# Gates, a projection, decay sums and the decayed state moved inside one tile of a gated delta-rule kernel

## The chip, the cores and the metric

The kernel runs on one core of a Trainium2 chip. The metric is device time in microseconds (us) of one execution. Engines are written as in the profile: PE (TensorE matmul), PEld (its weight loads), DVE (VectorE), ACT (ScalarE), POOL (GpSimd), SP (SyncE, which here issues DMAs).

## The reference, cut to what matters

```python
xn  = layernorm(x)                                  # x: 4 x 2048 tokens x 256
q,k = silu(short_conv(xn @ Wq)), silu(short_conv(xn @ Wk))   # 8 heads of 128, 4 taps
v   = silu(short_conv(xn @ Wv))                     # 8 heads of 64
beta, g = sigmoid(xn @ Wb), -exp(A_log) * softplus(xn @ Wa + dt_bias)
# per token: S *= exp(g); u = (v - k.S) * beta; S += k u; o = q.S      (gated delta rule)
o   = rmsnorm(o) * norm_w * silu(xn @ Wg)           # Wg gives the "gates"
out = x + o @ Wo + moe_top2(xn)                     # 8 experts, ReLU, hidden 512
```

## The kernel before, in words

There are three stages one behind the other: norm and routing, the experts, and the attention, which begins at about 780 us of the profile and which alone the change touches. The four sequences are the four *lanes*: a chunk is 32 tokens of each lane (128 rows), a tile is four chunks, c = 0 to 3, and there are 16 tiles. In the code `m` is the tile whose state is scanned and `f = m + 1` the next one, whose inputs are made beside it.

Each engine has its own written-out order; engines meet only at semaphores. `wait(engine, name, n)` blocks that engine's whole queue until the event has been counted n times.

The order on PE has two parts. `scan(m, par, f)` runs the four chunks: `read_keys` (k.S), `solve` (L1069), `read_queries` (q.S, L1057), `apply_state` in two halves (L1085), `apply_scores`, `turn` (L1108) and `out` (L1117) of earlier chunks, and after each chunk one projection of the next tile. `project(f, 0)`, called P0 below, stands ahead of `solve(m, 0)`. `after_keys(f, par, m)` then does what is left for the next tile: `keys` (L1008, 256 small matmuls), the projections P4 to P9 (L967, P4 and P5 values, P6 to P9 queries), the four gates (`project_gate`, L979), `tokens` (L1037, transposed keys), `values`, `norms`, and `queries` (L1018, 256 small matmuls).

A projection's result goes through ACT (`tap3`, L1216, the last tap), then DVE (`taps`, six operations at L1376 and a small head fix at L1382), then ACT again (`silu`, L1229). The banks pA and pC hold one projection each; P6 waits for the taps of pair 4, P7 for those of pair 5, and so on. On DVE, `invert` runs a chain of 60 dependent small operations (L1447, L1449), ends in the transposition of Y (L1451), and fills the time between them with the entries of `others()`: the taps of pairs 4 to 9, `values`, `out`, the first `read` and `residual`. `scale_out` (L1509, L1513) makes O3 from O. `apply_state` on DVE is L1476.

On POOL, `read` (L1669) makes the decayed state Sd of a chunk in two halves, `factor` (L1683, L1686) the RMS factor `fo` for which `scale_out` waits, `decay_sums` (L1656) the input of `decays`, and `key_halo` small products for the head fix.

The transposed tokens `xt` have one buffer. SP loads the next tile's (`load_columns`, L906) once all ten projections and all four gates of this tile are done, and P0 of the next tile waits for it:

```python
wait(sp, "proj_ready", PAIRS * m)
wait(sp, "gate_ready", GROUP * m)
sp.dma_start(xt[:, :, :], ...)
```

On ACT, at `scan`'s chunk 0, `tap3(f, 0)` stands ahead of `spread(m, 0)` (L1279), which copies the solved W out of PSUM and thereby starts the chain of the first chunk.

Of the kernel before, what the change touches and what calls it, by code (L numbers as in the profile page):

```python
# [20 lines left out]
GROUP = 4  # L21
GT = GROUP * P
D = 256
DC = D // P
# [729 lines left out]
def attention(nc, keep, dims, loaded_params, NPARAM, xf, xnT_d, yg_d, stat_d, of):  # L754
# [11 lines left out]
    with ExitStack() as ctx:  # L766
# [115 lines left out]

        def turned(c):

            return pC[:, 1, :] if c + 1 < GROUP else pD
# [58 lines left out]
        def _(pe):  # L944
# [25 lines left out]
            def project_gate(m, c):  # L970
                if c == 0:
                    wait(pe, "oT_done", GROUP * m)
                elif c == 1:
                    wait(pe, "fin_done", GROUP * m)
                else:
                    wait(pe, "gate_done", GROUP * m + c - 1)
                for d in range(DC):
                    for l in range(LANES):
                        last = MM(token_bank(c)[lane_rows(l), :], xt[:, d, xt_cols(l, c)], wg[:, d, :], start=(d == 0), stop=(d == DC - 1),  # L979
                                  tile_position=(0, CT * l))  # L980
                last.then_inc(s["gate_ready"], 1)
# [40 lines left out]
            def values(m, c):  # L1022
                n = GROUP * m + c
                wait(pe, "silu_done", PAIRS * m + KP + VP)
                if c < 2:
                    wait(pe, "gate_done", GROUP * m + 3 + c)
# [25 lines left out]
            def read_queries(m, c):  # L1052
                n = GROUP * m + c
                wait(pe, "oT_done", n - 1)
                for h in range(H):
                    for l in range(LANES):
                        last = MM(pC[lane_rows(l), 1, DV * h:DV * h + DV], qT[:, h, lane_cols(l, c)], S[:, l, DV * h:DV * h + DV],  # L1057
                                  start=True, stop=True, tile_position=(0, CT * l))
                last.then_inc(s["s_read"], 1)
# [60 lines left out]
            def after_keys(f, par, m):  # L1120
# [3 lines left out]
                project(f, 4)  # L1124
# [7 lines left out]
                tokens(f, par, 0, 0)  # L1132
                project_gate(f, 1)
                tokens(f, par, 0, 1)
                project(f, 6)
                project_gate(f, 2)
                tokens(f, par, 1, 0)
                project(f, 7)
                project_gate(f, 3)
                tokens(f, par, 1, 1)  # L1140
                project(f, 8)
                values(f, 0)
                values(f, 1)
                norms(f, 0)
                project(f, 9)
                values(f, 2)
                values(f, 3)
                norms(f, 1)
                read_keys(f, par, 0)
                norms(f, 2)  # L1150
                queries(f, par, 0)
                queries(f, par, 1)

            def first():
                project(0, 0)
                decays(0, 0)
                project(0, 1)
                decays(0, 1)
                project(0, 2)
                project(0, 3)  # L1160
                after_keys(0, 0, None)

            def scan(m, par, f):
                more = f is not None
                for c in range(GROUP):
# [14 lines left out]
                    if more and c in (0, 3):  # L1180
                        decays(f, c // 3)
                    apply_state(m, c, 0)
                    apply_scores(m, par, c)
                    if c in (1, 2):
                        tokens(m, par, c + 1, 1)
# [3 lines left out]
                    if more and c < 3:  # L1189
                        project(f, c + 1)  # L1190
# [10 lines left out]
        def _(act):  # L1201
# [36 lines left out]
            def silu_gate(m, c):  # L1238
                wait(act, "gate_ready", GROUP * m + c + 1)
                wait(act, "o3_done", GROUP * m)  # L1240
                A(gate[:, c, :], token_bank(c), ACT.Silu).then_inc(s["gate_done"], 1)
# [46 lines left out]
            def after_keys(f, par, m):  # L1288
# [6 lines left out]
                silu_gate(f, 1)  # L1295
                tokens(f, par, 0, 1)
                silu(f, par, 4)
                tap3(f, par, 6)
                silu_gate(f, 2)
                tokens(f, par, 1, 0)  # L1300
                silu(f, par, 5)
                tap3(f, par, 7)
                silu_gate(f, 3)
                tokens(f, par, 1, 1)
                silu(f, par, 6)
                squares(f, par, 6)
                tap3(f, par, 8)
                silu(f, par, 7)
# [3 lines left out]
                squares(f, par, 8)  # L1312
                silu(f, par, 9)
                squares(f, par, 9)

# [13 lines left out]
            def scan(m, par, f):  # L1329
                more = f is not None  # L1330
                other = 1 - par
                for c in range(GROUP):
# [7 lines left out]
                    if more and c in (0, 3):  # L1340
                        decays(f, other, c // 3)
# [6 lines left out]
                    if more:  # L1348
                        silu(f, other, c)
                if more:  # L1350
# [7 lines left out]
        def _(dve):  # L1358
# [162 lines left out]
            def after_keys(f, par, m):  # L1521

                if m is not None:
                    scale_out(m, 3)
                keys(f, par, 0)
                keys(f, par, 1)

                def others():
# [3 lines left out]
                    yield from taps(f, par, 4)  # L1532
# [62 lines left out]
        def _(pool):  # L1595
# [92 lines left out]
            def after_keys(f, par, more):  # L1688
                read(f, par, 0, 0)
                read(f, par, 0, 1)  # L1690
# [5 lines left out]
            def first():  # L1696
# [3 lines left out]
                decay_sums(0, 0, 1)  # L1700
                after_keys(0, 0, True)

            def scan(m, par, f, last):
                more = f is not None
                for c in range(GROUP):
                    if more and c == 0:
                        decay_sums(f, 1 - par, 0)
                    if c < 3:
                        read(m, par, c + 1, 0)
                    squares(m, c)  # L1710
                    if c < 3:
                        read(m, par, c + 1, 1)
                    factor(m, c)
# [32 lines left out]
```

## Time and profile before

| | us |
|---|---|
| median of three runs | 2886.49 (2883.82 to 2887.98) |
| profiled execution, its own time | 2876.93 |
| its span, first to last instruction | 2874.0 |
| PE busy | 2317.7 (81%) |
| DVE busy | 2058.5 (72%) |
| ACT busy | 1257.2 (44%) |
| POOL busy | 1155.0 (40%) |
| mean granted clock of PE | 0.937 of full |

The profile shows one execution. Its own time, 2876.93 us, is 2.9 us more than its span. In the attention stage a stretch of 126 us repeats for each tile; windows 126 us wide had PE busy for 100.8 to 105.0 us and DVE for 106.4 to 110.3 us. Rows are read as: start in us, length in us, engine, line, operation, output<-inputs, shape, count, and in brackets the idle time of the engine ahead of it with what ended that idle time.

### The profile page before, as it was taken

How to read it: one execution, taken by the hardware profiler on the slowest of the kernel's cores; microseconds unless marked ns; L12 is line 12 of the kernel's file. 1: busy time of each engine (PE TensorE's matmuls, PEld its weight loads, DVE VectorE, ACT ScalarE, POOL GpSimd, SP SyncE). 2: the span in 40 equal slices, each digit the busy share in tenths (PEclk: the TensorE clock that was granted, in tenths of full speed). 3: DMA queues.
4: the chain of work that ended last, by engine and by line, in shares of the span. 5: the costliest groups of instructions: out<-in, count | busy, mean ns of one | idle time of the engine just before them, and what ended most of it. 6: DMA issues, size and time to landing. Idle time of an engine off the chain costs nothing.

```text
span 2874.0 us, 93085 instructions
## 1 busy us (share of the span) xinstructions
PE 2317.7 (81%) x36510; PEld 1694.6 (59%) x36542; DVE 2058.5 (72%) x3917; ACT 1257.2 (44%) x3093; POOL 1155.0 (40%) x1152
## 2 busy tenths in 40 slices
PE   4635999999767887878797787879788787878776
PEld 4534999999625564646555464655546464655546
DVE  6662232222258888898988888888988888898885
ACT  0002444443244554545554454555545454555442
POOL 3773444444422433435243342524233342524323
PEclk9997999999888998989999999999999899999988
DMA  5563222222200101011010101011010101101010
GB/s 173 196 229 122 73 72 72 73 72 71 65 16 13 38 6 36 6 37 32 11 33 12 39 7 37 12 31 31 13 38 6 37 7 36 32 12 40 6 28 9
DMA packets 105638, 135.00 MB, mean 47 GB/s; under 512 B 39360, under 2 KB 78816, under 8 KB 105056
## 3 DMA queue, kind: packets, MB, share of 16 engines
q0 software_dynamic: 23552, 61.38, 7.2%
q1 hardware_dynamic: 62448, 40.55, 5.4%
q10 hardware_dynamic: 19312, 28.33, 2.8%
q8 instruction: 253, 4.15, 0.6%
q14 instruction: 73, 0.60, 0.1%
HBM read 76.18 MB, written 54.00 MB: 45 GB/s over the span
## 4 chain that ended last, share of the span: by engine, by line
PE 34%; DVE 19%; issue 11%; ACT 6%; POOL 2%; DMA 0%; DVEq 0%; POOLq 0%; SPq 0%; ACTq 0%
PE att_psA L967 11%; DVE att_cv L1376 8%; PE att_psC L967 4%; PE att_psS L1117 4%; PE att_psS L1085 3%; PE att_psS L979 3%; DVE att_lane_t L1447 3%; DVE att_lanes L1449 3%; PE att_psC L1069 2%; PE att_psA L1008 2%; ACT att_W L1279 2%; PE att_psC L1048 2%; ACT att_t L1266 1%; DVE att_cv L1382 1%; PE att_psB L1000 1%
## 5 line engine op out<-in xcount | busy, mean ns | idle before, releaser
L1669 POOL TENSOR_TENSOR att_Sd<-att_S,att_mst 128x1024 f32<-128x1024 f32 x128 | 249.4, 1953 | 689.1 <-DVE att_S L1476 689.1
L1376 DVE SCALAR_TENSOR_TENSOR att_cv<-att_psA,att_cw,att_cv 128x508 f32<-128x508 f32 (+2 forms) x672 | 469.4, 733 | 43.5 <-ACT att_cv L1216 43.4
L967 PE MATMUL att_psA<-att_xt,att_wqkv 128*128 128x512 f32 x896 | 428.1, 622 | 59.1 <-DVE att_cv L1382 43.5
L967 PEld LDWEIGHTS att_psA<-att_xt,att_wqkv 128*128 128x128 f32 x896 | 168.4, 198 | 249.9 <-issue 194.3
L1085 PE MATMUL att_psS<-att_W,att_ktok 128*128 128x128 f32 x2048 | 259.5, 281 | 18.8 <-DVE att_S L1476 11.9
L734 PE MATMUL moe_psHT<-moe_xT,moe_w1s 128*128 128x128 f32 x2176 | 268.2, 277 | 0.0
L1085 PEld LDWEIGHTS att_psS<-att_W,att_ktok 128*128 128x128 f32 x2048 | 246.4, 196 | 36.1 <-issue 22.6
L744 PE MATMUL moe_psY<-moe_w,moe_hT 128*128 x1088 | 258.2, 381 | 0.0
L734 PEld LDWEIGHTS moe_psHT<-moe_xT,moe_w1s 128*128 128x128 f32 x2176 | 256.7, 194 | 0.2
L701 DVE TENSOR_TENSOR moe_y<-moe_psY,moe_b2b 128x256 f32<-128x256 f32 x136 | 57.8, 425 | 273.1 <-PE moe_psY L744 273.1
L1376 DVE SCALAR_TENSOR_TENSOR att_cv<-att_psC,att_cw,att_cv 128x500 f32<-128x500 f32 (+2 forms) x288 | 204.5, 733 | 58.7 <-ACT att_cv L1216 58.7
L675 ACT ACTIVATE moe_hT<-moe_psHT,moe_b1T 128x128 f32<-128x128 f32 x544 | 155.1, 368 | 201.8 <-PE moe_psHT L734 201.8
L1279 ACT ACTIVATE att_W<-att_psC 32x512 f32<-32x512 f32 x256 | 150.5, 588 | 183.1 <-PE att_psC L1069 180.0
L744 PEld LDWEIGHTS moe_psY<-moe_w,moe_hT 128*128 128x128 f32 x1088 | 197.4, 191 | 21.1
L1476 DVE TENSOR_TENSOR att_S<-att_psS,att_Sd 128x1024 f32<-128x1024 f32 x128 | 156.1, 1220 | 70.0 <-PE att_psS L1085 70.0
L638 POOL DMA_DIRECT2D expert_out<-moe_y x136 | 105.2, 774 | 232.2 <-DVE moe_y L701 216.6
L967 PE MATMUL att_psC<-att_xt,att_wqkv 128*128 128x512 f32 x384 | 181.3, 616 | 1.6 <-issue 1.6
L693 DVE COPY moe_w1s<-moe_w 128x1024 f32 x136 | 94.4, 694 | 120.3 <-issue 108.0
L1447 DVE TENSOR_TENSOR att_lane_t<-att_lanes 128x30 f32<-128x30 f32 (+14 forms) x480 | 160.1, 334 | 7.4 <-issue 0.2
L1449 DVE TENSOR_TENSOR att_lanes<-att_lanes,att_lane_t 128x30 f32<-128x30 f32 (+14 forms) x480 | 157.9, 329 | 7.7
L632 POOL DMA_INDIRECT moe_xt<-xn_rows,moe_ids x136 | 132.1, 971 | 73.2 <-issue 40.5
L1266 ACT ACTIVATE att_t<-att_psC,att_mst 128x64 f32<-128x64 f32 x512 | 112.1, 347 | 102.2 <-PE att_psC L1057 102.2
(238 smaller groups left out, 4391.1 us busy)
## 6 DMA issues: line engine op xcount, KB each, us to landing
expert_out<-moe_y POOLq DMA_DIRECT2D x136, 128.0 KB, 2.0
route_x_in<-in_L_attn_x_dram SPq DMA_DIRECT2D x64, 128.0 KB
xn_rows<-route_xn ACTq DMA_DIRECT2D x16, 512.0 KB, 3.7
xn_cols<-route_xnT ACTq DMA_DIRECT2D x16, 512.0 KB, 3.7
moe_w<-in_L_ffn_W_dram ACTq DMA_DIRECT2D x2, 4096.0 KB, 24.2
att_xt<-xn_cols SPq DMA_DIRECT2D x16, 512.0 KB, 4.3
att_xr<-in_L_attn_x_dram SPq DMA_DIRECT2D x64, 128.0 KB
out_dram<-att_xr SPq DMA_DIRECT2D x256, 32.0 KB, 1.7
```

The source lines that it names most:

```text
L675: last = nc.scalar.activation(hT[:, par, c], psHT[par][:, c * P:(c + 1) * P], ACT.Relu, bias=b1T[:, bass.ds(e * HC + c, 1)])
L734: last = nc.tensor.matmul(psHT[par][:, c * P:(c + 1) * P], w1s[:, par, d, c * P:(c + 1) * P], xT[:, par, d], start=(d == 0), stop=(d == DC ...
L744: last = nc.tensor.matmul(psY[par][:, 0:D], hT[:, par, c], w2[:, bass.ds(e, 1), c].rearrange("p o n -> p (o n)"), start=(c == 0), stop=(c ...
L967: last = MM(pair_bank(j)[:, h, :], wqkv[:, c, (2 * j + h) * P:(2 * j + h + 1) * P], xt[:, c, :], start=(c == 0), stop=(c == DC - 1))
L1085: last = MM(pS[:, h // 4, 2 * DV * (h % 4):2 * DV * (h % 4) + 2 * DV], ktok[:, c % 2, h, :], W[:, h, 2 * two:2 * two + 2, :], start=True, ...
L1266: last = A(t2[:, DV * h:DV * h + DV], pC[:, 1, DV * h:DV * h + DV], ACT.Copy, scale=mst[:, par, c, 2, h:h + 1])
L1279: last = A(W[r, :, l, :], heads(pC[r, 0, :]), ACT.Copy)
L1376: V.scalar_tensor_tensor(out=late, in0=by_lane(src[:, h, :])[:, :, 0:LT - d], scalar=cw[:, 2 * j + h, TAPS - 1 - d:TAPS - d], in1=late, op ...
L1447: link(V.tensor_tensor(tmp, lanes[:, j + 1:32, j:j + 1].to_broadcast([P, 31 - j, j]), lanes[:, j:j + 1, 0:j].to_broadcast([P, 31 - j, j]), ...
L1449: link(V.tensor_tensor(lanes[:, j + 1:32, 0:j], lanes[:, j + 1:32, 0:j], tmp, op=ALU.add))
L1476: V.tensor_tensor(new, pS[:, :, :].rearrange("p b (h l v) -> p (b h) l v", l=2, v=DV), old, op=ALU.add).then_inc(s["s_done" if two else "s ...
L1669: G.tensor_tensor(new, old, bc(mst[:, par, c, 4 + 2 * two:6 + 2 * two, :], 3, DV), op=ALU.mult).then_inc(s["sd_done" if two else "sd_half" ...
```

## The change

What it does, engine by engine:

- PE: P4 moves from behind `keys` to the end of chunk 3. `decays(f, 0)` moves behind `apply_scores` of chunk 0, and `decays(f, 1)` behind `turn` of chunk 3. The gates, which stood at P6 to P8, now stand: 0 as before, 1 behind P6, 2 behind the first `read_keys`, 3 behind `queries` as the last thing of `after_keys`. `values(0)`, `values(1)` go ahead of P8.
- Gates 2 and 3 go into the bank pC[:, 1] (`gate_bank`) and no longer into pD and pE. `read_queries` of chunk 0 now waits for all four gates' `silu_gate`.
- ACT: `decays(f, 1)` goes behind `silu(f, 3)`, the gates' activations move with the gates.
- DVE: the first two of the six tap operations of pair 4 go between `scale_out(m, 3)` and `keys`.
- POOL: the next tile's first decayed state (`read(f, ..., 0)`, two halves) moves from behind `factor(m, 3)` into chunk 3, its second half between `squares` and `factor`.

```diff
@@ PE
+        def gate_bank(c):
+            return token_bank(c) if c < 2 else pC[:, 1, :]
...
                 elif c == 1:
                     wait(pe, "fin_done", GROUP * m)
+                elif c == 2:
+                    wait(pe, "taps_done", PAIRS * (m + 1) - 1)
                 else:
-                    wait(pe, "gate_done", GROUP * m + c - 1)
+                    wait(pe, "gate_done", GROUP * m + 3)
...
             def read_queries(m, c):
                 wait(pe, "oT_done", n - 1)
+                if c == 0:
+                    wait(pe, "gate_done", GROUP * (m + 1))
@@ PE after_keys
                 keys(f, par, 0)
                 keys(f, par, 1)
-                project(f, 4)
...
                 project_gate(f, 0)
                 tokens(f, par, 0, 0)
+                project(f, 6)
+                tokens(f, par, 0, 1)
                 project_gate(f, 1)
-                tokens(f, par, 0, 1)
-                project(f, 6)
-                project_gate(f, 2)
+                project(f, 7)
                 tokens(f, par, 1, 0)
-                project(f, 7)
-                project_gate(f, 3)
-                tokens(f, par, 1, 1)
-                project(f, 8)
                 values(f, 0)
                 values(f, 1)
+                project(f, 8)
+                tokens(f, par, 1, 1)
                 norms(f, 0)
-                project(f, 9)
                 values(f, 2)
                 values(f, 3)
+                project(f, 9)
                 norms(f, 1)
                 read_keys(f, par, 0)
+                project_gate(f, 2)
                 norms(f, 2)
                 queries(f, par, 0)
                 queries(f, par, 1)
+                project_gate(f, 3)
@@ PE scan
-                    if more and c in (0, 3):
-                        decays(f, c // 3)
                     apply_state(m, c, 0)
                     apply_scores(m, par, c)
+                    if more and c == 0:
+                        decays(f, 0)
...
                     if c:
                         turn(m, c - 1)
-                    if more and c < 3:
+                    if more and c == 3:
+                        decays(f, 1)
+                    if more:
                         project(f, c + 1)
@@ DVE after_keys
+                values_first = taps(f, par, 4)
                 if m is not None:
                     scale_out(m, 3)
+                for _ in range(2):
+                    next(values_first)
                 keys(f, par, 0)
@@ POOL scan
                     if c < 3:
                         read(m, par, c + 1, 0)
+                    elif more:
+                        read(f, 1 - par, 0, 0)
                     squares(m, c)
                     if c < 3:
                         read(m, par, c + 1, 1)
+                    elif more:
+                        read(f, 1 - par, 0, 1)
                     factor(m, c)
```

## Rows read from the trace of the kernel before

**Rows 1.** Timeline of DVE around the change from one tile to the next.

```profile
1967.32 1.23 DVE L1476 TENSOR_TENSOR att_S<-att_psS,att_Sd 128x1024 f32<-128x1024 f32 x1 [0.68 <-PE att_psS L1085]
1975.78 2.38 DVE L1509 TENSOR_TENSOR att_O<-att_O,att_fo 128x512 f32<-128x512 f32 x1 [1.53 <-POOL att_fo L1686]
...
2000.14 1.40 DVE L1376 SCALAR_TENSOR_TENSOR att_cv<-att_psC,att_cw,att_cv 128x508 f32<-128x508 f32 x2 [3.73 <-ACT att_cv L1216]
...
2006.02 0.75 DVE L1376 SCALAR_TENSOR_TENSOR att_cv<-att_psA,att_cw,att_cv 128x508 f32<-128x508 f32 x1 [0.86 <-ACT att_cv L1216]
...
2039.27 1.92 DVE L1451 STREAM_TRANSPOSE att_Y<-att_lanes 128x1024 f32<-128x1024 f32 x1
...
2049.04 1.02 DVE L1382 TENSOR_TENSOR att_cv<-att_cv,att_corr 128x24 f32<-128x24 f32 x1
...
2062.29 1.23 DVE L1476 TENSOR_TENSOR att_S<-att_psS,att_Sd 128x1024 f32<-128x1024 f32 x1 [1.71 <-PE att_psS L1085]
```

**Rows 2.** Timeline of PE in the same stretch, chunk 3 to P9.

```profile
1964.15 1.12 PE L1000 MATMUL att_psB<-att_qg,tri_gt 128*128 128x512 f32 x2
...
1970.55 0.60 PE L1108 MATMUL att_psC<-ident,att_O 128*128 128x128 f32 x4
1974.30 3.13 PE L1008 MATMUL att_psA<-att_kT 128*32 128x32 f32 x226 [3.15 <-ACT att_kT L1229]
...
1979.38 3.70 PE L967 MATMUL att_psC<-att_xt,att_wqkv 128*128 128x512 f32 x8
1982.92 1.89 PE L1117 MATMUL att_psS<-att_wo,att_oT 128*128 128x256 f32 x8
...
1985.09 3.60 PE L967 MATMUL att_psA<-att_xt,att_wqkv 128*128 128x512 f32 x8
...
1990.34 1.92 PE L979 MATMUL att_psS<-att_wg,att_xt 128*32 128x512 f32 x16
1992.20 0.66 PE L1037 MATMUL att_psB<-ident,att_kT 128*128 128x128 f32 x4
...
2001.00 3.60 PE L967 MATMUL att_psA<-att_xt,att_wqkv 128*128 128x512 f32 x8
...
2011.86 3.70 PE L967 MATMUL att_psA<-att_xt,att_wqkv 128*128 128x512 f32 x8
```

**Rows 3.** Timeline of PE: queries to the first solve; last row, a cold projection at the start.

```profile
2027.42 2.90 PE L1018 MATMUL att_psS<-att_qT,att_kT 128*32 128x32 f32 x200 [5.91 <-ACT att_qT L1229]
...
2032.83 1.91 PE L1057 MATMUL att_psC<-att_S,att_qT 128*32 128x64 f32 x63
...
2035.89 3.70 PE L967 MATMUL att_psA<-att_xt,att_wqkv 128*128 128x512 f32 x8
2041.34 1.10 PE L1069 MATMUL att_psC<-att_R,att_Y 32*32 32x64 f32 x64 [1.75 <-DVE att_Y L1451]
...
796.79 6.70 PE L967 MATMUL att_psA<-att_xt,att_wqkv 128*128 128x512 f32 x8 [5.22 <-DVE att_cv L1382]
```

**Rows 4.** Windows of 3.5 us behind queries: busy time, then PEclk, DMA share, GB/s.

```profile
1015.10:1018.60 3.50, 2.51 (x77) 2.13 (x69) 3.16 (x10) 0.50 (x3) 0.00 (x0) 0.50 0.03 5
...
1396.00:1399.50 3.50, 1.57 (x81) 1.17 (x70) 3.18 (x10) 1.74 (x8) 0.00 (x0) 1.00 0.02 5
...
2670.40:2673.90 3.50, 3.18 (x105) 2.60 (x95) 3.18 (x10) 1.44 (x8) 0.00 (x0) 0.58 0.02 5
```

**Rows 5.** Timeline of ACT, in chunk 3 and in the next tile's chunk 0.

```profile
1965.68 1.28 ACT L1247 ACT_TABLE_LOAD   x1
...
2042.50 2.40 ACT L1279 ACTIVATE att_W<-att_psC 32x512 f32<-32x512 f32 x4 [1.52 <-PE att_psC L1069]
```

**Rows 6.** Timeline of POOL, the factor of chunk 1.

```profile
2070.07 1.89 POOL L1686 TENSOR_TENSOR att_fo<-att_f,att_mhalf 128x8 f32<-128x8 f32 x1
```

**Rows 7.** The load of xt: its issue on SP's queue, and issue to landing of all 16.

```profile
2015.59 0.55 SPq L906 DMA_DIRECT2D att_xt<-xn_cols  x1
...
DMA to landing us min/median/max: 3.9/4.3/4.6
```

More of the change, by code:

```diff
@@ L974, in project_gate @@
                     wait(pe, "fin_done", GROUP * m)
+                elif c == 2:
+                    wait(pe, "taps_done", PAIRS * (m + 1) - 1)
                 else:
-                    wait(pe, "gate_done", GROUP * m + c - 1)
+                    wait(pe, "gate_done", GROUP * m + 3)
                 for d in range(DC):
                     for l in range(LANES):
-                        last = MM(token_bank(c)[lane_rows(l), :], xt[:, d, xt_cols(l, c)], wg[:, d, :], start=(d == 0), stop=(d == DC - 1),
+                        last = MM(gate_bank(c)[lane_rows(l), :], xt[:, d, xt_cols(l, c)], wg[:, d, :], start=(d == 0), stop=(d == DC - 1),
                                   tile_position=(0, CT * l))
@@ L1025, in values @@
                 if c < 2:
-                    wait(pe, "gate_done", GROUP * m + 3 + c)
+                    wait(pe, "gate_done", GROUP * m + 1 + c)
                 else:
@@ L1160, in first @@
                 project(0, 3)
+                project(0, 4)
                 after_keys(0, 0, None)
@@ L1240, in silu_gate @@
                 wait(act, "o3_done", GROUP * m)
-                A(gate[:, c, :], token_bank(c), ACT.Silu).then_inc(s["gate_done"], 1)
+                A(gate[:, c, :], gate_bank(c), ACT.Silu).then_inc(s["gate_done"], 1)
             def decays(m, par, cp):
@@ L1294, in after_keys @@
                 tokens(f, par, 0, 0)
-                silu_gate(f, 1)
-                tokens(f, par, 0, 1)
                 silu(f, par, 4)
                 tap3(f, par, 6)
-                silu_gate(f, 2)
-                tokens(f, par, 1, 0)
+                tokens(f, par, 0, 1)
+                silu_gate(f, 1)
                 silu(f, par, 5)
                 tap3(f, par, 7)
-                silu_gate(f, 3)
-                tokens(f, par, 1, 1)
+                tokens(f, par, 1, 0)
                 silu(f, par, 6)
@@ L1307, in after_keys @@
                 tap3(f, par, 8)
+                tokens(f, par, 1, 1)
                 silu(f, par, 7)
@@ L1312, in after_keys @@
                 squares(f, par, 8)
+                silu_gate(f, 2)
                 silu(f, par, 9)
                 squares(f, par, 9)
+                silu_gate(f, 3)
             def first():
@@ L1339, in scan @@
                         tokens(m, par, c + 1, 0)
-                    if more and c in (0, 3):
-                        decays(f, other, c // 3)
+                    if more and c == 0:
+                        decays(f, other, 0)
                     if c:
@@ L1349, in scan @@
                         silu(f, other, c)
+                    if more and c == 3:
+                        decays(f, other, 1)
                 if more:
@@ L1531, in others @@
                         yield
-                    yield from taps(f, par, 4)
+                    yield from values_first
                     if m is not None:
@@ L1688, in after_keys @@
             def after_keys(f, par, more):
-                read(f, par, 0, 0)
-                read(f, par, 0, 1)
                 if more:
@@ L1700, in first @@
                 decay_sums(0, 0, 1)
+                read(0, 0, 0, 0)
+                read(0, 0, 0, 1)
                 after_keys(0, 0, True)
```

## The prediction

> **What bounds the kernel now.** On the page PE (81% busy) and DVE (72%) lead, but no share tells which of them sets the end, so I read the chain of waits over one tile (the one whose next-tile work starts near 1974 us) and then the timeline of each engine there. A tile costs 126 us, and the bound changes twice in it. (a) From the end of chunk 3 to P7, PE is the bound. It idles 3.15 us for the last key activation, then works without a break from 1974.30 to the end of P7 at 2004.54 [rows 2], and DVE, which only takes up what PE projected, stands still for 3.73 us before pair 6 and 0.86 us before pair 7 [rows 1]. The same two idle times stand in all 15 next-tile stretches, at 3.13 to 4.10 and 0.85 to 0.86 us. (b) From 2006.02 to Y, ready at 2041.19, DVE is busy throughout [rows 1]; PE even idles 5.91 us before `queries` [rows 3]. (c) In the scan the two alternate in a chain.
>
> So the gates moved out of (a) are worth their PE time, and whatever is put between `queries` and `solve` is free only up to the slack there. That slack is small: P0 starts at 2035.89, takes 3.70, and `solve` starts 1.75 us later, for Y [rows 3]. In 7 of 14 tiles P0 runs longer (up to 5.40 us) or starts later, and `solve` follows it with 0 to 0.2 us of idle time.
>
> **Part 1, the chain up to P7 (gain).** When can P4 start? `decays(f,1)` (1.12 us, [rows 2]) leaves the place before chunk 3's first state half; DVE waited 0.68 us there for PE [rows 1], so the chain moves forward by 0.65. `turn` of chunk 2 then ends at 1971.15 - 0.65 = 1970.5 [rows 2], the decays follow to 1971.6, and the bank pC is free, because t2 no longer stands behind ACT's exp table load of 1.28 us [rows 5]. P4 starts at 1971.5 in what was idle time. From there by distances of starts in [rows 2]: P4 3.54, keys 5.08 (1974.30 to 1979.38), out and turn 2.17, P5 and out 5.25, gate 1.86, tokens 0.58, P6 3.54, tokens 0.58, gate 1.86, P7 3.54: together 28.0, so P7 ends at 1999.5 instead of 2004.54. DVE took pair 7 up 1.48 us behind P7 (2004.54 to 2006.02, through ACT), so now at 2001.0: **5.0 us earlier**.
>
> Is DVE itself ready by then? It loses stalls of 3.73 + 0.86 and does two tap operations (1.40, [rows 1]) before the keys; by my count it would reach pair 6 at about 1994.4 and the result of P6 at 1995.2, then pair 7 at 2000.3: both still short waits for PE, so PE keeps the bound. POOL's second Sd half now stands before the factor. In chunk 1, which has that order, `fo` ends 9.67 us behind the start of the first state half (2062.29 to 2071.96, [rows 1, 6]); in chunk 3 that gives 1966.65 + 9.67 = 1976.3 instead of 1975.7. But `scale_out`'s first operation needed 2.38 us beside the Sd products [rows 1], where some 0.7 is its length elsewhere; beside the small halo products I expect 1 us in all. It ends near 1978.8 and the taps near 1980.1, while `keys` on PE end at 1980.2, so neither costs. If both went wrong the cost would be at most 1.5 us a tile; I take 0.
>
> From pair 7 on DVE's work is what it was, but two filler operations fewer have been passed, so 1.3 more chain links (0.4 us each) stand behind the last taps: Y comes 4.5 us earlier, `queries` can start 5.0 us earlier.
>
> `decays(f,0)` behind `apply_scores` delays chunk 0's second state half on PE by up to 0.7 us, but DVE is at its head fix until 2050.06 [rows 1]: 0, between 0 and 1.12. ACT's table loads stay two pairs a tile.
>
> **Part 2, the wait that is added (loss).** With gate 3 last, `xt` of the next tile is loaded only behind `queries` and gate 3, where before it was issued at 2015.59, right behind P9 (start 2011.86, length 3.70), 20 us ahead of P0 [rows 2, 7]. P0 waits for it, and behind P0 stand PE's `solve`, and on ACT `tap3(f,0)` and then `spread`. SP's queue also holds the statistics load behind it; POOL's decay sums, the only user then, have 8 us to spare. Counted from the start of `queries`:
> - queries, with their break in the middle: 5.41 (2027.42 to 2032.83, [rows 3]).
> - gate 3: 1.86 at full clock. The windows of 3.5 us there show a granted clock of 0.50 to 0.65 in 11 of 14 tiles and 1.00 in three, mean 0.64 [rows 4]; 1.86 / 0.64 = 2.9. Ends at 8.3.
> - SP's issue 0.2, landing 4.3 (3.9 to 4.6) [rows 7]: 12.8. `read_queries` and `norms` (1.91 at half clock plus 1.1) fit inside.
> - P0: 3.6 at full clock, 3.70 to 5.40 over 14 tiles; I take 4.0. Ends at 16.8.
> - `spread` needs tap3 behind P0, 1.45 us (2039.6 to 2041.0, as ACT's tap3 follows): it starts at 18.25.
>
> Before, `spread` started at 2042.50, 15.1 behind `queries` [rows 3, 5], on average over the tiles 15.2. Loss: 18.25 - 15.2 = **3.05 us**. Bounds: gate warm, landing 3.9, P0 3.6, short queries (4.9): 15.9, a loss of 0.7; gate cold 3.7, landing 4.6, P0 as slow as the 6.70 of [rows 3]: 22.1, a loss of 6.9.
>
> The Trainium skill ("TensorE: Matmul & The Clock Gate", HAM oscillation — how this bites in real kernels) warns that matmuls behind a DMA wait start each time at the half clock. By it P0 would take 6.7 and not 4.0, and the time would be that of the second rival below; whether it bites here depends on how much of the wait `read_queries` and `norms` fill.
>
> The same skill ("DMA: Bandwidth & Descriptors", Anatomy of one DMA) puts a transfer at a fixed 2.0 us and its bytes at 436 GB/s. As an estimate that is 3.2 us for these 512 KB where the rows have 4.3, and would make the loss 1.1 smaller.
>
> **Sum.** Per tile -5.0 + 3.05 = -1.95. Fourteen tiles: -27. The last tile has no P0 behind it, so it gains what Y gains, -4.5. The first has shorter stalls (2.4 and 0.5) but P4 lands wholly in idle time: about -4 + 3, so -1. Together -33 us on the profiled execution, 2876.93 to 2844. That run lies 9.6 us under the median of the runs shown; the same difference off 2886.49 gives 2853.5.
>
> **Rivals.**
> 1. *The load comes cheap* (chance 0.13): gate 3 runs warm and P0 too; loss near 0.9 us a tile, -4.1 x 14 - 6 = -63: 2823. For it: three tiles of 14 have the full clock there. Against: eleven do not.
> 2. *The single xt buffer takes over, cold* (0.14): P0 at the half clock behind the wait. It decides from the point where the loss passes 5.0 us, which is P0's end at 18.75. With gate 3.4 and P0 6.7 it ends at 20.0, loss 6.3, +1.3 x 14 - 5 = +13: **2900, slower**. For it: the clock is already low in 11 of 14 tiles when gate 3 starts [rows 4]. Against: gate, reads and norms fill all but about 2 us, and before P0 ran cold from end to end in no tile.
> 3. *No change* (0.09): the gain is 1 us smaller (POOL's products do hold up `scale_out`) and the loss 1 larger; -5 us and less: 2884.
> 4. *The forecast* (0.64): net -1 to -3 a tile, 2838 to 2868.
>
> Faster: 0.64 + 0.13 = 0.77. A measurement of this kernel can tell 0.2% (6 us) from no change: within it 0.08, slower 0.15. The range holds the forecast and part of both sides: 2828 to 2888; the forecast's own range is 2838 to 2868.
>
> **What would show it.** Part 1: in the profile after, P4 at L967 before the keys with little idle time, DVE's stalls before pairs 6 and 7 below 1.5 us, P4's start to P7's end 28 us. Part 2: the issue at L906 behind the last L979 row, a PE idle time before P0 ended by the DMA (none before), `solve` directly behind P0 and DVE idle before chunk 0's first taps; from start of `queries` to `spread` 18.2 us where it was 15.2. Were the tile's period to fall by 4 us or more, part 2 is wrong; were it not to fall though DVE's stalls are gone, rival 2 is right.

## The result and the profile after

The changed kernel takes 2816.11 us (median of 8 runs, 2811.25 to 2822.69) beside 2884.48 us before (8 runs, 2881.49 to 2889.96): ratio 0.9759, 95% interval 0.9747 to 0.9772, 68 us less. I forecast 33 us less, in a range from 2828 to 2888. The sign was right, the size is half of what came, and the time lies outside the range. The profiled execution took 2816.26 us (span 2814.6), 60.7 less than that of before; the rest of the 68 is that the profiled run of before lay 7.6 below its median.

From the page after: busy time, granted clock in tenths, the chain that ended last, and the row of the projections into pA (name and count, busy us, mean ns, idle ahead of it, what ended most of that).

```profile
PE 2296.0 (82%) x36510; PEld 1668.7 (59%) x36542; DVE 2042.3 (73%) x3917; ACT 1249.6 (44%) x3093; POOL 1153.4 (41%) x1152
...
PEclk9997999999979999999999999999999999999998
...
PE 27%; DVE 18%; issue 14%; ACT 6%; POOL 3%; DMA 2%; DVEq 0%; POOLq 0%; SPq 0%; ACTq 0%
...
L971 PE MATMUL att_psA<-att_xt,att_wqkv 128*128 128x512 f32 x896 | 431.2, 626 | 85.2 <-DMA att_xt<-xn_cols 34.2
```

Every engine has as many instructions as before (PE 36510, DVE 3917, ACT 3093, POOL 1152), yet PE was busy for 22 us less (2317.7 before), at a mean granted clock of 0.955 instead of 0.937. New is the DMA of xt in the chain and 34.2 us of PE idle ahead of P0 that this DMA ended: the wait that part 2 of the prediction had added is there. The busy shares do not say where 68 us went; the stretch from one tile to the next does. PE from chunk 3 to P7, which answers to [rows 2]:

```profile
1936.22 2.02 PE L1093 MATMUL att_psS<-att_W,att_ktok 128*128 128x128 f32 x16 [0.39 <-DVE att_S L1488]
1938.08 0.60 PE L1116 MATMUL att_psC<-ident,att_O 128*128 128x128 f32 x4
1938.52 1.02 PE L1006 MATMUL att_psB<-att_qg,tri_gt 128*128 128x512 f32 x2
1939.59 3.60 PE L971 MATMUL att_psC<-att_xt,att_wqkv 128*128 128x512 f32 x8
1943.12 2.02 PE L1014 MATMUL att_psA<-att_kT 128*32 128x32 f32 x213
1947.11 0.58 PE L1014 MATMUL att_psA<-att_kT 128*32 128x32 f32 x43 [1.97 <-issue]
1947.62 2.00 PE L1125 MATMUL att_psS<-att_wo,att_oT 128*128 128x256 f32 x8
...
1963.46 3.70 PE L971 MATMUL att_psA<-att_xt,att_wqkv 128*128 128x512 f32 x8
```

P4 follows turn and decays without a gap, the keys follow P4, and P7 (the last row) ends at 1967.0, its length taken as the 3.54 us of the forecast: 27.4 us from P4's start, where I had 28.0. The 3.15 us of idle time ahead of the keys are gone. DVE, which answers to [rows 1]:

```profile
1944.54 0.84 DVE L1521 TENSOR_TENSOR att_O<-att_O,att_fo 128x512 f32<-128x512 f32 x1 [1.53 <-POOL att_fo L1701]
1945.41 0.69 DVE L1525 TENSOR_TENSOR att_O<-att_O,att_gate 128x512 f32<-128x512 f32 x1
1946.02 1.39 DVE L1388 SCALAR_TENSOR_TENSOR att_cv<-att_psC,att_cw,att_cv 128x508 f32<-128x508 f32 x2
1947.33 1.28 DVE L1427 TENSOR_TENSOR att_Y<-att_psA,att_AT 128x512 f32<-128x512 f32 x2
...
1962.66 0.75 DVE L1388 SCALAR_TENSOR_TENSOR att_cv<-att_psC,att_cw,att_cv 128x508 f32<-128x508 f32 x1 [1.02 <-ACT att_cv L1226]
...
1968.58 0.75 DVE L1388 SCALAR_TENSOR_TENSOR att_cv<-att_psA,att_cw,att_cv 128x508 f32<-128x508 f32 x1 [0.54 <-ACT att_cv L1226]
```

The stalls ahead of pairs 6 and 7 are 1.02 and 0.54 us here, from 3.73 and 0.86 (over the 14 tiles 1.0 to 1.95, and 0.54). `scale_out` takes 0.84 and 0.69 us instead of 2.38 for its first operation. The stretch from the queries to solve answers to [rows 3]:

```profile
1989.01 3.09 PE L1024 MATMUL att_psS<-att_qT,att_kT 128*32 128x32 f32 x212 [5.03 <-ACT att_qT L1239]
...
1994.29 3.58 PE L985 MATMUL att_psC<-att_wg,att_xt 128*32 128x512 f32 x14
1998.66 1.10 PE L1065 MATMUL att_psC<-att_S,att_qT 128*32 128x64 f32 x64 [0.79 <-ACT att_gate L1251]
1999.55 0.65 PE L996 MATMUL att_psB<-att_sq,att_sel 128*32 128x128 f32 x16
2002.68 3.70 PE L971 MATMUL att_psA<-att_xt,att_wqkv 128*128 128x512 f32 x8 [2.48 <-DMA att_xt<-xn_cols]
2006.31 1.10 PE L1077 MATMUL att_psC<-att_R,att_Y 32*32 32x64 f32 x64
...
1136.91 5.40 PE L971 MATMUL att_psA<-att_xt,att_wqkv 128*128 128x512 f32 x8 [4.08 <-DMA att_xt<-xn_cols]
...
2001.60 1.94 DVE L1463 STREAM_TRANSPOSE att_Y<-att_lanes 128x1024 f32<-128x1024 f32 x1
```

Gate 3 runs slowly (3.58 us), P0 then waits 2.48 us for the DMA (15 such waits, 1.74 to 4.08 us), and `solve` starts as P0 ends, 17.3 us behind the queries, though Y was there at 14.5 (the last row, of DVE). The row ahead of it is P0 in the tile with the longest wait.

To see where time went in every run, I read five marks in each tile from the timelines and took means over the same 14 tiles: **a** start of queries to `spread` of chunk 0, **b** to `spread` of chunk 1, **c** to that of chunk 3, **d** to DVE's first tap of pair 7, **e** to the next queries. The columns come from one profiled execution of each kernel, in microseconds, with the median time of all its runs beside:

```
kernel                     a      b      c      d      e     tile    median
before                   15.37  15.73  31.70  43.15  21.32  127.28   2884.5
after                    18.11  15.24  32.40  37.68  20.44  123.88   2816.1
after_again              18.43  15.24  31.88  38.15  20.44  124.14   2815.4
gates_old                16.12  16.24  31.73  40.45  20.84  125.39   2845.4
p4_back                  17.97  15.24  32.31  38.87  21.14  125.53   2841.1
taps_back                17.86  15.24  31.99  37.64  21.14  123.88   2815.6
pool_read_back           18.61  15.24  32.16  38.56  20.47  125.04   2820.5
decays1_back             18.24  15.24  31.91  38.48  20.45  124.33   2825.7
gate3_early              16.97  16.66  32.01  38.05  20.45  124.13   2819.5
gate3_early_sums_late    16.12  16.23  31.91  38.57  20.45  123.27   2808.3
g3_early_warm            19.19  15.26  31.92  38.17  20.46  124.99   2825.5
g3_early_p0_held         16.69  15.25  32.05  38.00  20.45  122.45   2798.0
xt2_sums_late            16.05  15.78  32.03  38.13  20.44  122.42   2791.5
before_warm              18.80  15.26  31.98  43.49  21.36  130.87   2925.2
```

In the profiled pair the tile fell by 3.40 us, which is 47.6 over 14 tiles; another 9.6 us went ahead of the second tile's queries, 2.2 behind the last ones. "after" and "after_again" are the same kernel: their c and d differ by half a microsecond in opposite directions, because single long PE gaps marked "issue" fall elsewhere, while c and d together agree within 0.05 and a differs by 0.3. So c and d are read together here (before 74.85, after 70.08), and a difference of 0.3 in a says nothing. The row of pool_read_back comes from its slowest execution (2835.3, its median is 2820.5).

### The profile page after: what moved, and what is told of

Read it like the earlier page. It is cut to its first block, busy times and chain, and to the rows that moved or that the text cites. A ratio compares the mean times of both kernels' runs of the same rounds, so it can differ in the third digit from the quotient of the medians.

```text
span 2814.6 us, 93101 instructions
## 1 busy us (share of the span) xinstructions
PE 2296.0 (82%) x36510; PEld 1668.7 (59%) x36542; DVE 2042.3 (73%) x3917; ACT 1249.6 (44%) x3093; POOL 1153.4 (41%) x1152
## 4 chain that ended last, share of the span: by engine, by line
PE 27%; DVE 18%; issue 14%; ACT 6%; POOL 3%; DMA 2%; DVEq 0%; POOLq 0%; SPq 0%; ACTq 0%
DVE att_cv L1388 11%; PE att_psA L971 8%; PE att_psS L1125 4%; PE att_psC L971 3%; PE att_psS L1093 2%; PE att_psS L1024 2%; DMA att_xt<-xn_cols 2%; ACT att_W L1289 2%; PE att_psC L985 2%; PE att_psC L1054 1%; DVE att_vr L1421 1%; ACT att_t L1276 1%; ACT att_cv L1226 1%; PE att_psA L1014 1%; DVE att_cv L1394 1%
## 5 line engine op out<-in xcount | busy, mean ns | idle before, releaser
L971 PE MATMUL att_psA<-att_xt,att_wqkv 128*128 128x512 f32 x896 | 431.2, 626 | 85.2 <-DMA att_xt<-xn_cols 34.2
L1684 POOL TENSOR_TENSOR att_Sd<-att_S,att_mst 128x1024 f32<-128x1024 f32 x128 | 243.4, 1902 | 541.1 <-DVE att_S L1488 541.1
L1093 PEld LDWEIGHTS att_psS<-att_W,att_ktok 128*128 128x128 f32 x2048 | 244.2, 195 | 49.3 <-ACT att_W L1289 34.2
L1671 POOL TENSOR_TENSOR att_qg<-tri_q,att_mst 128x512 f32<-128x512 f32 x32 | 33.3, 1040 | 528.9 <-DMA att_mst<-token_stats 525.4
L1488 DVE TENSOR_TENSOR att_S<-att_psS,att_Sd 128x1024 f32<-128x1024 f32 x128 | 155.9, 1218 | 60.7 <-PE att_psS L1093 60.7
L1224 ACT ACTIVATE att_tails<-att_psA 128x24 f32<-128x24 f32 x112 | 21.3, 190 | 345.2 <-PE att_psA L971 345.2
L971 PE MATMUL att_psC<-att_xt,att_wqkv 128*128 128x512 f32 x384 | 172.7, 593 | 0.8
```

The costliest lines, as they stand in the source:

```text
L971: last = MM(pair_bank(j)[:, h, :], wqkv[:, c, (2 * j + h) * P:(2 * j + h + 1) * P], xt[:, c, :], start=(c == 0), stop=(c == DC - 1))
L1093: last = MM(pS[:, h // 4, 2 * DV * (h % 4):2 * DV * (h % 4) + 2 * DV], ktok[:, c % 2, h, :], W[:, h, 2 * two:2 * two + 2, :], start=True, ...
L1488: V.tensor_tensor(new, pS[:, :, :].rearrange("p b (h l v) -> p (b h) l v", l=2, v=DV), old, op=ALU.add).then_inc(s["s_done" if two else "s ...
L1684: G.tensor_tensor(new, old, bc(mst[:, par, c, 4 + 2 * two:6 + 2 * two, :], 3, DV), op=ALU.mult).then_inc(s["sd_done" if two else "sd_half" ...
```

## The experiments

**First set: which part carries what.** Each takes one part of the change back.

All but the gates. Their order, banks and waits are the old ones, and so are the places of `tokens`, `values`, P8 and P9 among them (PE's order, shortened):

```diff
-                project_gate(f, 0); tokens; project(f, 6); tokens; project_gate(f, 1); project(f, 7) ...
-                project_gate(f, 2) behind read_keys, project_gate(f, 3) behind queries
+                project_gate(f, 0); tokens; project_gate(f, 1); tokens; project(f, 6)
+                project_gate(f, 2); tokens; project(f, 7); project_gate(f, 3); tokens ...
```

> All of the change except the gates: their order, banks and waits are those of the kernel before. Theory A: P7 ends one gate and one token group later (2.4 us), and the wait for xt is gone (2.7 us), so the two cancel: 2816 within 10, ratio 0.973 to 0.979; P0 waits for no DMA and DVE's stalls ahead of pairs 6 and 7 are together about 3.5 us. Rival: the gates carry most of the gain of the whole change: 2845 or more, ratio 0.986 or more.

Measured: 2845.4 us, ratio 0.9857 (0.9828 to 0.9887). DVE's first taps of pairs 6 and 7 in the tile near 1980 us:

```profile
1982.88 0.75 DVE L1384 SCALAR_TENSOR_TENSOR att_cv<-att_psC,att_cw,att_cv 128x508 f32<-128x508 f32 x1 [3.51 <-ACT att_cv L1222]
1988.76 0.75 DVE L1384 SCALAR_TENSOR_TENSOR att_cv<-att_psA,att_cw,att_cv 128x508 f32<-128x508 f32 x1 [0.49 <-ACT att_cv L1222]
...
2003.27 1.00 DVE L1457 TENSOR_TENSOR att_lanes<-att_lanes,att_lane_t 128x234 f32<-128x234 f32 x1
...
2002.97 1.04 POOL L1667 TENSOR_TENSOR att_qg<-tri_q,att_mst 128x512 f32<-128x512 f32 x1 [17.47 <-DMA att_mst<-token_stats]
```

The stalls are nearly as expected (3.5 and 0.5 us, where I had 3.5 for both together), but the time is the rival's: the gates are worth 29 us (2816.1 beside 2845.4), not 0. In the table the late gates pay 2.0 us in a, not 2.7, and win 2.1 in c and d together, 0.4 in e, and **1.0 in b**, where nothing was changed. That last number I had no reason for. The table's 1.5 us a tile are 21 us over 14 tiles; 6 more went ahead of the second tile's queries, and the profiled run of gates_old lay 2 us below its median. The last two rows belong to e: POOL's decay sums run beside one step (a link) of DVE's chain, which takes 1.00 us there and 0.40 elsewhere.

P4 behind the keys, and the two taps with it:

```diff
-                    if more:
+                    if more and c < 3:
                         project(f, c + 1)
...
                 keys(f, par, 1)
+                project(f, 4)
```

> Changed kernel, but projection 4 again behind the keys, and DVE's two taps of pair 4 again behind its keys. My prediction's reading: P4 fills the 3.15 us that PE stood idle ahead of the keys, so its return costs 3.1 us a tile, 47 us (2863, ratio 0.992). Theory A now: with the exp table load behind the last key activation, the keys could start only 0.8 us after P4's present start, so the return costs 0.8 us a tile, 12 us: 2828, ratio 0.980.

Measured: 2841.1, ratio 0.9839 (0.9808 to 0.9871): 26 us, 1.7 a tile, between the two. PE and ACT there:

```profile
1951.36 2.10 PE L1014 MATMUL att_psA<-att_kT 128*32 128x32 f32 x222 [0.65 <-ACT att_kT L1239]
1955.84 0.50 PE L1014 MATMUL att_psA<-att_kT 128*32 128x32 f32 x34 [2.38 <-issue]
1956.28 5.40 PE L971 MATMUL att_psC<-att_xt,att_wqkv 128*128 128x512 f32 x8
```

The idle time ahead of the keys is 0.65 us, as theory A had it, but P4, now behind keys and their gap, takes 5.40 us in this tile and 4.45 in the next instead of 3.60. c and d together are 1.1 and e is 0.7 us longer.

The taps alone:

```diff
-                for _ in range(2):
-                    next(values_first)
                 keys(f, par, 0)
```

> Changed kernel, but DVE's first two taps of pair 4 not ahead of its keys. Theory A: up to pair 7 PE sets the pace and DVE's waits of 1.0 and 0.54 us take the 1.4 us up: at most 0.2 us a tile there. Behind pair 7 two more fillers have been passed, so Y comes 0.4 us earlier relative to the last taps, but the order of links and taps is again the one of before. In all -3 to +6 us (2813 to 2822). Rival: the other order of links and taps is what gave 0.9 us a tile behind pair 7; then +10 to +13 us (2826 to 2829), and the stretch from pair 7 to the queries is 21.3 instead of 20.4 us.

Measured: 2815.6, ratio 0.9756 (0.9736 to 0.9776), no difference. e is 21.14, as the rival said, and yet the time is that of the changed kernel: the queries come 0.7 us later behind pair 7, but a is 0.25 and c and d together are 0.45 us shorter. So 0.7 of the 0.88 us that e fell by from the kernel before to the changed one are an order of links and taps that is worth nothing by itself.

POOL's first decayed state behind the factor again:

```diff
-                    elif more:
-                        read(f, 1 - par, 0, 0)      # and the second half
...
             def after_keys(f, par, more):
+                read(f, par, 0, 0)
+                read(f, par, 0, 1)
```

> Changed kernel, but POOL makes the next tile's first decayed state again behind the factor, beside scale_out. Theory A: scale_out takes 3 us longer (2.4 and 2.3 us instead of 0.84 and 0.69), the keys' products on DVE end 2.5 us later and P5, which waits for them, 1.3 us later; with PE the bound up to P7 that costs 1.3 us a tile, 20 us: 2836, ratio 0.983. Rival (my prediction's reading): scale_out ends ahead of PE's keys anyway, so it costs 0 to 0.5 us a tile: 2816 to 2824.

Measured: 2820.5 (2815.9 to 2835.3), ratio 0.9769 (0.9747 to 0.9791). DVE there:

```profile
1951.67 2.38 DVE L1521 TENSOR_TENSOR att_O<-att_O,att_fo 128x512 f32<-128x512 f32 x1 [1.53 <-POOL att_fo L1701]
1954.08 2.27 DVE L1525 TENSOR_TENSOR att_O<-att_O,att_gate 128x512 f32<-128x512 f32 x1
```

The 3.1 us of slower `scale_out` are back and cost 5 us in all, 0.3 a tile, of the order of the interval: PE's chain covers most of them, as the prediction said.

The second decays ahead of the state update and of t2:

```diff
+                    if more and c == 3:             # PE; the same on ACT, ahead of read
+                        decays(f, 1)
                     apply_state(m, c, 0)
```

> Changed kernel, but the second decays of the next tile again in their old place, ahead of the state update on PE and ahead of t2 on ACT, with the exp table load there. Theory A: P4 waits for ACT's turn instead of PE's decays and starts 0.3 to 0.6 us later, O and with it the factor 1 us later, the key activation later but under P4: 0.6 us a tile, 5 to 12 us: 2821 to 2828. Rival: the whole table load (1.28 us and the exp 0.6) was on the path: 1.9 us a tile, 28 us: 2844.

Measured: 2825.7, ratio 0.979 (0.9764 to 0.9815): 10 us, 0.7 a tile, theory A. Beside these ran the changed kernel itself:

> The changed kernel itself, as the base of the runs beside it: ratio 0.976 to the kernel before; spread 18.1 us behind the queries' start.

Measured: 2815.35, ratio 0.9748 (0.9726 to 0.9771); a is 18.4 us. The parts add up: gates 29, P4 with the taps 25, decays 10, POOL 5, together 69 to 70 beside a whole of 68 to 70. Each of the four is uncertain by 6 to 9 us by its interval, so that the sum fits so closely is partly chance.

**Second set: why the wait for xt costs so little.** Gate 3 into the idle time ahead of the queries:

```diff
                 norms(f, 2)
+                project_gate(f, 3)
                 queries(f, par, 0)
                 queries(f, par, 1)
-                project_gate(f, 3)
```

> Changed kernel, with gate 3 on TensorE ahead of the queries instead of behind them, and its activation ahead of the last query silu. Theory A: the changed kernel loses 2.7 us a tile (spread starts 18.1 us behind the queries' start instead of 15.4) only because the load of xt waits for gate 3. Then the load is issued about 2.5 us before the queries, lands under them, spread is back at 15.4, the 5 us of idle PE ahead of the queries hide the gate, and 14 x 2.7 = 38 us go: about 2778, ratio to the kernel before 0.963. With the sums' input loaded earlier, POOL's decay sums run beside DVE's chain again, up to +0.4 us a tile. Rival B: the loss is the half clock after the idle time and the short slack ahead of solve, whatever stands there; then at most 0 to 15 us go (2800 to 2816).

ACT's work for gate 3 moves with it. Measured: 2819.5, ratio 0.9767 (0.9744 to 0.9791). P0 waits for no DMA in any tile, and nothing was gained; theory A has fallen in its size. Two things took the place of the wait. One is on DVE (a row of DVE, then one of POOL):

```profile
1126.39 1.15 DVE L1459 TENSOR_TENSOR att_lane_t<-att_lanes 128x234 f32<-128x234 f32 x1
...
1126.24 1.04 POOL L1671 TENSOR_TENSOR att_qg<-tri_q,att_mst 128x512 f32<-128x512 f32 x1 [25.05 <-DMA att_mst<-token_stats]
```

The statistics now land early, POOL's decay sums run beside the chain, and the link beside them takes 1.15 us instead of 0.40. Y is ready 15.2 us behind the queries instead of 14.5. That is tested by holding the sums until Y is there:

```diff
                     if more and c == 0:
+                        wait(G, "elim", INVERT * (m + 1))
                         decay_sums(f, 1 - par, 0)
```

> The kernel with gate 3 ahead of the queries, and POOL made to wait for the finished Y before the next tile's first decay sums. Theory: the 0.9 us a tile that fell between DVE's pair 7 and the queries beyond what I forecast is in part the decay sums (1.04 us on POOL) that before ran beside DVE's chain (one link took 0.76 instead of 0.40 us). Then this is 0.4 us a tile, about 6 us, faster than gate3_early, and no link is long. Rival: the 0.9 us come from the order of DVE's own work alone; then this is equal to gate3_early within 2 us.

Measured: 2808.3, ratio 0.9728 (0.9705 to 0.9752), 11 us less than gate3_early, 0.75 us a tile: the decay sums are the cause, and dearer than the 0.4 I gave. Y is back at 14.5 us. In the changed kernel the late load of the statistics keeps the sums out of the chain at no cost.

The other is in PE. b is 16.2 to 16.7 us on average in these kernels and 15.24 to 15.26 in every tile of the changed one. PE of gate3_early_sums_late in a tile with b = 16.87, then its windows (stretch, its length, busy time of PE, PEld, DVE, ACT and POOL, then PEclk, DMA share, GB/s):

```profile
1130.61 3.70 PE L971 MATMUL att_psA<-att_xt,att_wqkv 128*128 128x512 f32 x8
1139.03 1.93 PE L1077 MATMUL att_psC<-att_R,att_Y 32*32 32x64 f32 x64 [4.72 <-DVE att_Y L1463]
1142.25 3.78 PE L1093 MATMUL att_psS<-att_W,att_ktok 128*128 128x128 f32 x16 [1.30 <-ACT att_W L1289]
1145.96 1.66 PE L1104 MATMUL att_psC<-att_W,att_AT 32*32 32x64 f32 x64
...
1128.90:1134.90 6.00, 5.41 (x128) 2.95 (x119) 5.42 (x18) 2.30 (x10) 0.00 (x0) 1.00 0.01 3
1134.90:1138.90 4.00, 0.00 (x0) 0.00 (x0) 3.83 (x7) 0.80 (x2) 0.00 (x0) 0.76 0.00 0
1138.90:1141.90 3.00, 1.93 (x64) 1.72 (x64) 2.97 (x7) 0.88 (x2) 1.04 (x1) 0.50 0.02 5
1141.90:1145.90 4.00, 3.65 (x16) 3.49 (x16) 1.22 (x2) 2.76 (x4) 0.00 (x0) 0.50 0.00 0
```

P0 ends at 1134.3, PE is idle for 4.72 us until Y, the granted clock falls from 1.00 to 0.50 (1.2 GHz) in that gap, and `solve` (1.93 instead of 1.09), the state update (3.78 instead of 2.05) and the scores (1.66 instead of 1.10) run at it. In 8 of 14 tiles b is above 16 us. In the changed kernel P0, late as it is, ends where `solve` begins, and the clock is up. That is theory C. All 14 profiles bear it out: of their 210 first chunks that have a P0, the 169 with a granted clock of 1.00 from `solve` to the next `spread` take 15.23 to 15.27 us, and the 41 with a lower one take 16.3 to 17.4. Its test adds work on PE, behind a wait for the input of `solve`, and leaves the order of the rest:

```diff
                             project(f, 0)
+                            wait(pe, "r_done", GROUP * m + 1)
+                            for _ in range(6):
+                                MM(pC[:, 0, :], wqkv[:, 0, 0:P], xt[:, 0, :], start=True, stop=True)
```

> The kernel with gate 3 ahead of the queries and the decay sums late, plus six useless 128x512 matmuls on TensorE between P0 and solve of chunk 0 (into a bank that solve overwrites; results unchanged). Theory C: when P0 no longer waits for xt it ends 0.3 to 5.3 us ahead of solve, the granted clock falls in that gap in about half the tiles, solve then takes 1.9 instead of 1.1 us and the first chunk 16.9 instead of 15.24 us; the late P0 of the changed kernel had kept the clock up, which is why taking the wait away gave nothing. Then more matmuls there make it faster: spread to the next chunk's spread falls from 16.23 on average to 15.3 or 15.6, and 0.5 to 1 us a tile go, though the matmuls delay solve in the tiles where P0 was late: 2798 to 2808. Rival: the slow first chunk comes from the order of transfers or from code fetch, and more work on PE only delays: 2812 or more.

Measured: 2825.5, ratio 0.9786 (0.9768 to 0.9805). The same tile:

```profile
1137.10 5.31 PE L1185 MATMUL att_psC<-att_xt,att_wqkv 128*128 128x512 f32 x12
1142.35 1.09 PE L1077 MATMUL att_psC<-att_R,att_Y 32*32 32x64 f32 x64
1144.75 2.05 PE L1093 MATMUL att_psS<-att_W,att_ktok 128*128 128x128 f32 x16 [1.31 <-ACT att_W L1292]
1146.73 1.10 PE L1104 MATMUL att_psC<-att_W,att_AT 32*32 32x64 f32 x64
...
1137.00:1142.00 5.00, 5.00 (x13) 2.09 (x11) 4.75 (x9) 1.35 (x3) 1.04 (x1) 1.00 0.01 3
1142.00:1146.00 4.00, 2.69 (x76) 2.19 (x76) 0.00 (x0) 2.43 (x5) 0.00 (x0) 1.00 0.00 0
```

The time lies where the rival had it, but the rival's reason has fallen: b is 15.26 in all 14 tiles, as theory C said. The six matmuls take 5.31 us, twice what I had counted, and a grew by 3.1. The same matmuls in the kernel before:

> The kernel before, with the same six useless matmuls between P0 and solve of chunk 0. Theory C: there the first chunk took 15.25 us where solve followed P0 closely and 16.3 to 16.8 us in six of 14 tiles where it did not; these six fall to 15.3, but solve comes up to 2.5 us later in the tiles where P0 ended late: -0.5 and about +1.0 us a tile, in all 2883 to 2900, with the first chunk at 15.3 on average. Rival: the first chunk stays at 15.7.

Measured: 2925.2, ratio 1.0138 (1.0117 to 1.016), slower than expected for the same reason (a grew by 3.4 us); b fell from 15.73 to 15.26, in every tile. The clock had cost the kernel before 0.5 us a tile.

P0 held back so that it ends near Y (on the base of gate3_early_sums_late):

```diff
                         if more:
+                            wait(pe, "elim", INVERT * m + 60)
                             project(f, 0)
```

> Same base (gate 3 early, sums late), with P0 held back until 60 of the 69 steps of DVE's chain for this tile are done, so that it ends about when Y does. Theory C: P0 stands right ahead of solve again, the first chunk takes 15.3 us in all tiles; P0 itself starts at the half clock in some and then ends up to 1.5 us late: spread 16.0 to 17.0 behind the queries' start, 0.3 to 1.1 us a tile gained over the base, 2793 to 2806. Rival: the clock is not what counts: then P0's delay is a loss, 2810 to 2820.

Measured: 2798.0, ratio 0.9696 (0.9678 to 0.9713); its base had 0.9728 (0.9705 to 0.9752). The same tile as shown above of its base:

```profile
1131.25 6.66 PE L971 MATMUL att_psA<-att_xt,att_wqkv 128*128 128x512 f32 x8 [2.07 <-DVE att_lane_t L1460]
1137.84 1.10 PE L1077 MATMUL att_psC<-att_R,att_Y 32*32 32x64 f32 x64
```

A pure delay of P0 makes the kernel 9 to 10 us *faster* (the tile falls by 0.82 us): b is 15.25 in all tiles. P0 itself runs near the half clock in some tiles (granted 0.54 in the one shown; 6.6 to 6.8 us in five of them), and a is 0.6 longer.

Last, gate 3 stays where the change put it, but xt gets a second buffer, and the sums are held as above:

```diff
-        xt = sb("xt", [P, DC, GT])
+        xt = sb("xt", [P, 2, DC, GT])               # t2 shares osq's memory
...
-                wait(sp, "proj_ready", PAIRS * m)
-                wait(sp, "gate_ready", GROUP * m)
+                wait(sp, "proj_ready", PAIRS * (m - 1))
+                wait(sp, "gate_ready", GROUP * (m - 1))
+                if m:
+                    sp.wait_ge(xt_loaded, 16 * m)   # and the same for the statistics
```

> The changed kernel with gate 3 last, but xt in two buffers, so that the next tile's load is issued a tile ahead (t2 shares the memory of the squared O, with one wait more on ScalarE), and the decay sums held until Y is there. Theory C: PE works through queries, gate 3, read_queries, norms and P0 without an idle time that lets the clock fall, P0 ends near 15 us, spread at 16.4 instead of 18.1 us behind the queries' start, the first chunk stays at 15.24: 1.7 us a tile, 24 us, 2790 (2784 to 2800). Rival: P0's end is set by cold queries and gate and not by the load: spread at 17.5 or later, 2807 or more.

Measured: 2791.45, ratio 0.9668 (0.9652 to 0.9684), the fastest of all, 25 us less than the changed kernel:

```profile
1987.17 0.65 PE L1000 MATMUL att_psB<-att_sq,att_sel 128*32 128x128 f32 x16
1987.74 3.70 PE L975 MATMUL att_psA<-att_xt,att_wqkv 128*128 128x512 f32 x8
1992.01 1.09 PE L1081 MATMUL att_psC<-att_R,att_Y 32*32 32x64 f32 x64 [0.56 <-DVE att_Y L1468]
...
1133.57 1.09 PE L1081 MATMUL att_psC<-att_R,att_Y 32*32 32x64 f32 x64 [1.64 <-DVE att_Y L1468]
1135.96 3.78 PE L1097 MATMUL att_psS<-att_W,att_ktok 128*128 128x128 f32 x16 [1.30 <-ACT att_W L1294]
```

Queries, gate 3, reads, norms and P0 now follow each other, and in ten of 14 tiles they end at most 0.6 us ahead of `solve`. a is 16.05. b is 15.78 on average and not 15.24 as expected, and the trace shows why: in the other four tiles P0 ended 1.6 to 2.1 us ahead of `solve`, the granted clock fell during the first chunk, and b is 16.9 to 17.4. The last two rows are of such a tile. A gap of that length did not always do it: in the kernel before, 1.75 and 1.60 us left b at 15.26.

## Why the prediction missed

**What bounds the kernel, part 1.** The mechanism was right. PE set the pace up to P7, and the stalls went as said. In the tile where it is shortest, d is 42.1 us before and 37.1 after, 5.0 less as forecast; c and d together fell by 4.8 on average. The edits that I costed at 0 cost nothing that shows: chunk 0 at full clock takes 15.24 us before and after, and `fo` and `scale_out` left PE's keys alone. Without the gates the change is worth 39 to 41 us. My terms give 36 to 39 (2.1 to 2.3 us in each of 15 tiles, the 0.5 that Y comes late taken off, and 4 at the start).

**Part 2, the added wait.** The wait itself came as its sum had it: queries, slow gate, SP, landing (4.4 us in the median), P0 near 4, `spread` at 18.25; measured 18.11, a loss of 2.74 where I had 3.05. The step that failed is the one behind it: *"P0 waits for it"* was booked as a pure loss of 3.05 in the sum "-5.0 + 3.05", as if the first chunk did not mind when P0 ran. It does. The late P0 stands directly ahead of `solve`, and the first chunk runs at full clock in every tile: 1.0 us a tile less than with the gates in their old place (16.24 to 15.24), and 0.5 less than in the kernel before.

How much of the miss is this? My terms have the gates at a loss of 2 us in all; they gained 29. That is 31 of the 35 us by which the gain was forecast too small, and the other parts are the last 4. Per tile, gates_old beside after: b fell by 1.0 where I had 0. a grew by 2.0 where my terms have 2.55 (18.25 less 15.2 and less the 0.5 by which Y comes late anyway). e fell by 0.4 where I had 0: POOL's decay sums, with "8 us to spare", no longer run beside DVE's chain; no run separates this 0.4 from the moved `values`. c and d together fell by 2.1 where I had 2.4. Together that is 1.66 us a tile, 23 over 14 tiles. 6 more are the first tile, 2 the low profiled run of gates_old. So the first chunk's clock is the largest term of the miss, and it is not all of it.

I had read the clock in the trace [rows 4] and used it for gate 3 and P0, but only up to P0's end; the bracket of 1.75 us ahead of `solve` in [rows 3] stands in a tile where it did no harm. The Trainium skill's warning that I cited ("TensorE: Matmul & The Clock Gate", HAM oscillation — how this bites in real kernels) bites here mainly at another wait than the one for the DMA. Behind a DMA wait of 2.48 us P0 took 3.70; it took 5.40 in two tiles of the changed kernel, behind waits of 4.08 and 2.34 us, and never the 6.7 of the second rival. The wait for Y of 4.72 us in gate3_early_sums_late was followed by a granted clock of 0.50. The estimate of 3.2 us for the landing fell short of the 4.0 to 6.3 measured (median 4.4): the fit that it used ("DMA: Bandwidth & Descriptors", Anatomy of one DMA, in the Trainium skill) is given for DMAs that GpSimd issues, and this one is issued by SP.

**The rivals.** Rival 1 gave 2823, near the result, by a mechanism that is not there: gate 3 ran at a granted clock of 0.50 to 0.78 in 12 of 14 tiles (3.58 us in the tile shown), and the loss was 2.74. That its time was near is luck. Rival 2's wait was there, its slow P0 only in part and in two tiles. Rival 3 fell.

**The first tile.** I gave it -1 net. Up to the second tile's queries 9.6 us went where my terms have 6. There `spread` came 16.6 us behind the queries before and 16.5 after, so the wait for xt cost nothing in this execution (in after_again it did, with 18.3). Two things met: the first queries took only 3.6 us and gate 3 only 1.9 at full clock, so the load was issued early, and before the change `solve` had itself run at half clock (1.93 us). The first chunk took 15.25 us instead of 17.01.

## What to carry to other kernels

A wait that is moved in front of a dense block of matmuls is not only a delay: it also decides where PE's idle time lies, and the work behind an idle time can run at the half clock, as it did here behind 4.72 us. So price an edit on PE up to the *next* idle time and the work behind it, and look in the windows for the granted clock at the first instructions of a latency chain; if an independent block is at hand, let it end where the chain begins. And a load that is issued earlier wakes whoever waited for it: ask what that engine then runs beside.

## What the runs showed of the hardware

- Delaying one projection (3.7 us of matmuls) until just ahead of the next dependent step made the kernel 9 to 10 us faster (2808.3 to 2798.0, ratios 0.9728 to 0.9696).
- The same first chunk took 15.23 to 15.27 us at a granted clock of 1.00 (169 times in 14 profiles) and 16.3 to 17.4 where the clock fell below (41 times).
- A 1.04 us product on POOL stretched one 0.40 us DVE link to 1.15 us; keeping the two apart gave 11 us in all (2819.5 to 2808.3).
- Each added 128x512 matmul with start and stop of its own took 0.88 us (5.31 for six) and stands as two records; P0's four matmuls of that size, 8 records, take 3.54.
- The 256 small matmuls of the keys took 4.4 to 5.2 us in 13 tiles of the changed kernel, with a gap of 1.8 to 2.6 us marked "issue" in the middle, and 2.39 us in the three tiles where no such gap stood; before, they took 4.5 to 5.6 us in 15 tiles and 3.58 in one. In the kernel before they took 4.5 to 5.0 us at a granted clock of 1.00 and 4.7 to 5.6 where it was 0.50 to 0.74. What this gap is was not tested.
